# Routing a top-2 mixture of experts in half tiles: 22 tiles of 128 rows, four of them shared by two experts, in place of 25

## The chip, the cores and the metric

The kernel runs on one core of a Trainium2 chip. Times are device microseconds (us) of one launch, as the median of several runs; the profile is one further execution, with its own time.

## The reference, cut to what matters

A patch embedding, one attention layer with sigmoid weights, and a feed-forward layer with eight experts, of which every token uses two. The change is in the routed experts:

```python
scores = jax.nn.softmax(xf @ gate_w.T, axis=-1)        # 1152 tokens, 8 experts
_, idx = lax.top_k(scores + gate_b, 2)
w = jnp.take_along_axis(scores, idx, axis=-1)
rw = jnp.zeros((T, E)).at[jnp.arange(T)[:, None], idx].add(w)
h = jax.nn.silu((einsum('td,edh->teh', xf, w1) + b1) * (einsum('td,edh->teh', xf, w3) + b3))
oe = einsum('teh,ehd->ted', h, w2) + b2                # D = 256, H = 352
y = einsum('te,ted->td', rw, oe)                       # + one shared expert, layer norm
```

## The kernel before, in words

Everything is written out by hand: each engine has one program, and semaphores set the order between them.

Embedding and attention come first. In attention, TensorE works on parts of its array: the product with the values (`attend`, L1189) puts four heads on four groups of 32 columns (output partitions 0, 32, 64, 96), and the scores (L1164) use two halves of 64 rows and two halves of 64 columns. Between them stand ordinary transposes on the whole array (`to_tokens`, L1174).

Then the routing is worked out on VectorE (`find_slots`, `find_experts`), with instructions that mostly wait for the one before (`link`), while TensorE runs the shared expert (`shared_up` L1297, `shared_down` L1316). Every expert's rows are rounded up to whole tiles of P = 128 rows, so 2304 (token, expert) pairs need at most R = (2304 - 8) // 128 + 8 = 25 tiles, whatever the data; all 25 are always run. A tile belongs to one expert, whose number is read from `eid` into a register.

Tile r then goes through: a gather by GpSimd (`xg`, L537), two transposes (`x_transpose`, L1227), the up projections (`up`: w3 in full fp32, L1239, which the engine runs as two passes per matmul; w1 as six products of halves `w1_hi`, `w1_lo`, `x_hi`, `x_lo`, L1243 to L1249), biases added and product taken on VectorE (`gate`, L932 and L942), silu on ScalarE (L711), three transposes (`hid_transpose`, L1258), the down projection (`down`, L1271, fp32), a copy (`keep_y`, L949) and a scatter by GpSimd (L545). TensorE's `step(r)` runs `up(r)`, `x_transpose(r + 1)`, `hid_transpose(r - 1)` and `down(r - 2)`. Steps 4 to 23 are a loop whose body is two steps.

All weights of all experts lie in SBUF, w1 only as its two halves. The biases b1 and b3 of all experts are loaded once, by SyncE, onto all partitions (L430, `b13`). SyncE does nothing between that and the last scatter.

Of the kernel before, what the change touches and what calls it, by code (L numbers as in the profile page):

```python
# [13 lines left out]
P = 128  # L14
# [4 lines left out]
def vit_layer(nc, wp_T, small, w1, b1, w3, b3, w2, b2, sw1, sw3, sw2, sb2, out):  # L19
# [32 lines left out]
    R = (TOP * TOK - E) // P + E  # L52
# [16 lines left out]
    with ExitStack() as ctx:  # L69
# [48 lines left out]
        tile_at = sb("tile_at", [P, R])  # L118
        code_b = sb("code_b", [P, TOP * NT], BF16)
# [137 lines left out]
        rbias_loaded = sem("rbias_loaded")  # L257
# [80 lines left out]
        LOOP0 = 4  # L338
        LOOP1 = R - 1
# [44 lines left out]
        def _(sp):  # L384
# [374 lines left out]
        def _(dve):  # L759
# [166 lines left out]
            def gate(r, u):  # L926
                e = dve.value_load(eid[0:1, bass.ds(r, 1)], min_val=0, max_val=E - 1)
# [3 lines left out]
                for i, (dst, done) in enumerate(((up1, up1_ready), (up3, up3_ready))):  # L931
                    v.tensor_tensor(dst, ps_lo[:, u * 2 + i, 0:HID], b13[:, bass.ds(e * H2 + i * HID, HID)],  # L932
# [41 lines left out]
            def find_slots():  # L974
                dve.wait_ge(prefix_done, 1)
                link(v.tensor_scalar(count_i[:, :], ps_hi[:, 2, NT * E:NT * E + E], float(P - 1), None, ALU.add))
                link(v.tensor_scalar(room[:, :], count_i[:, :], -P, None, ALU.bitwise_and))
                link(v.tensor_tensor(cmp_c[:, :, :], room[:, :].unsqueeze(1).broadcast_to([P, E, E]),
                                     tri_i[:, :, :], ALU.mult))
                link(v.tensor_reduce(sstart[:, :], cmp_c[:, :, :], AX.X, ALU.add))  # L980
                link(v.tensor_tensor(place[:, :, :], ps_hi[:, 2, 0:NT * E].rearrange("p (t e) -> p t e", e=E),
                                     sstart[:, :].unsqueeze(1).broadcast_to([P, NT, E]), ALU.add))
# [516 lines left out]
```

## Time and profile before

| | |
|---|---|
| median of 3 runs | 222.78 us (222.33 to 223.65) |
| the profiled execution | 223.68 us, of which the span from first to last instruction is 221.9 us |
| busy, share of the span | TensorE 93%, VectorE 57%, ScalarE 48%, GpSimd 42% |
| granted TensorE clock, mean | 0.989 of 2.4 GHz |
| bytes moved by DMA | 28.63 MB, mean 129 GB/s |

Read it from the busiest engine down: where TensorE has no gap over a stretch, that stretch costs what TensorE has to do in it.

### The profile page before, as it was taken

The numbers are of one execution on the slowest core, as the hardware profiler recorded it, in microseconds if no ns is written. First come the engines' busy times: TensorE is split into PE (matmuls) and PEld (weight loads), VectorE is DVE, ScalarE is ACT, GpSimd is POOL, SyncE is SP. The second block draws the span as 40 slices with busy tenths as digits, with TensorE's granted clock in tenths as the row PEclk, the third lists the DMA queues.
The fourth block names the chain that finished last, engine by engine and source line by source line (L and its number), as shares of the span: only waits on it lengthen the run. The fifth ranks groups of instructions, "written<-read, shape, count | busy, mean of one in ns | idle before, by whom it ended". The sixth has DMA issues, their size and how long they took to land.

```text
span 221.9 us, 5675 instructions
## 1 busy us (share of the span) xinstructions
PE 207.5 (93%) x1834; PEld 166.3 (75%) x1835; DVE 126.2 (57%) x366; ACT 106.4 (48%) x241; POOL 92.2 (42%) x132
## 2 busy tenths in 40 slices
PE   8889989998999999999999999999999999999770
PEld 7889866776766557776888888888888888887550
DVE  2789445454448879745464654645646556341672
ACT  5857697665562533144673443444435444321041
POOL 7700297666671000322355444554554533331061
PEclk9999999999999999999999999999999999999995
DMA  6999736565448860100122222122122221012934
GB/s 185 357 372 369 245 85 183 140 173 154 133 135 278 277 242 0 47 27 24 47 74 72 71 58 81 50 71 71 49 69 71 61 81 47 24 70 75 324 124 146
DMA packets 20103, 28.63 MB, mean 129 GB/s; under 512 B 2002, under 2 KB 16563, under 8 KB 20083
## 3 DMA queue, kind: packets, MB, share of 16 engines
q1 hardware_dynamic: 17684, 21.82, 30.4%
q0 software_dynamic: 2400, 6.56, 9.6%
q8 instruction: 12, 0.20, 0.4%
q14 instruction: 7, 0.06, 0.1%
HBM read 22.74 MB, written 5.64 MB: 128 GB/s over the span
## 4 chain that ended last, share of the span: by engine, by line
PE 68%; issue 9%; POOL 9%; DVE 7%; DMA 3%; ACT 1%; SPq 0%; DVEq 0%; POOLq 0%
PE ps_hi L1271 15%; PE ps_lo L1239 13%; PE ps_lo L1297 6%; PE ps_lo L1249 4%; PE ps_hi L1316 4%; PE ps_lo L1243 4%; PE ps_lo L1245 4%; PE ps_hi L1258 4%; POOL w_lo L517 3%; PE ps_hi L1189 3%; PE ps_lo L1164 2%; PE ps_hi L1227 2%; DMA yg<-y_rows 2%; PE ps_hi L1174 2%; PE ps_hi L1215 2%
## 5 line engine op out<-in xcount | busy, mean ns | idle before, releaser
L537 POOL DMA_INDIRECT xg<-h_rows,idx x25 | 24.4, 975 | 57.8 <-PE ps_hi L1227 36.7
L932 DVE TENSOR_TENSOR work<-ps_lo,scratch 128x352 f32<-128x352 f32 x50 | 23.9, 520 | 42.2 <-PE ps_lo L1249 42.2
L1271 PE MATMUL ps_hi<-w2s,hidT 128*128 x150 | 36.4, 380 | 0.0
L545 POOL DMA_INDIRECT y_rows<-yb,dest x25 | 24.7, 986 | 25.6 <-DVE yb L949 25.6
L1239 PE MATMUL ps_lo<-w3s,xT 128*128 x100 | 33.8, 459 | 0.4 <-ACT xT L703 0.4
L1271 PEld LDWEIGHTS ps_hi<-w2s,hidT 128*128 128x128 f32 x150 | 26.8, 191 | 2.7
L703 ACT ACTIVATE xT<-ps_hi 128x256 f32<-128x256 f32 x25 | 9.6, 382 | 36.1 <-PE ps_hi L1227 36.1
L1297 PE MATMUL ps_lo<-h1T,sw 128*128 128x384 f32 (+1 forms) x72 | 25.5, 493 | 0.3 <-DVE work L960 0.3
L598 ACT ACTIVATE scratch<-ps_lo 36x576 f32<-36x576 f32 x32 | 20.6, 645 | 10.5 <-PE ps_lo L1164 10.0
L1239 PEld LDWEIGHTS ps_lo<-w3s,xT 128*128 128x128 f32 x100 | 18.7, 189 | 7.2 <-issue 0.6
L1243 PE MATMUL ps_lo<-w_lo,x_hi 128*128 x50 | 22.8, 457 | 0.0
L711 ACT ACTIVATE work<-work 128x352 f32<-128x352 f32 x25 | 12.4, 496 | 16.1 <-DVE work L942 16.1
L1297 PEld LDWEIGHTS ps_lo<-h1T,sw 128*128 128x128 f32 (+1 forms) x72 | 12.4, 181 | 8.4 <-issue 3.0
L1245 PE MATMUL ps_lo<-w_hi,x_hi 128*128 x50 | 16.0, 321 | 0.0
L517 POOL TENSOR_TENSOR w_lo<-w1s,w_hi 128x352 fp32r<-128x352 f32 x16 | 14.5, 939 | 0.1
L827 DVE TENSOR_TENSOR scratch<-ps_hi,small_t 128x128 f32<-128x128 f32 x32 | 7.7, 282 | 10.2 <-PE ps_hi L1174 10.2
L667 ACT ACTIVATE work<-ps_lo,small_t 128x384 f32<-128x384 f32 (+1 forms) x9 | 5.2, 578 | 17.2 <-PE ps_lo L1297 17.2
L942 DVE TENSOR_TENSOR work<-work 128x352 f32<-128x352 f32 x25 | 13.0, 519 | 0.2
L949 DVE COPY yb<-ps_hi 128x256 f32<-128x256 f32 x25 | 10.5, 422 | 3.4 <-PE ps_hi L1271 3.4
L1258 PE MATMUL ps_hi<-ident,work 128*128 128x128 f32 (+1 forms) x75 | 12.3, 273 | 0.0
L1189 PE MATMUL ps_hi<-scratch 128*32 128x72 f32 x512 | 11.4, 229 | 0.8 <-ACT scratch L598 0.6
L1249 PE MATMUL ps_lo<-w_hi,x_lo 128*128 x50 | 12.2, 325 | 0.0
(187 smaller groups left out, 413.6 us busy)
## 6 DMA issues: line engine op xcount, KB each, us to landing
w1s<-in_w SPq DMA_DIRECT2D x8, 352.0 KB, 9.1
w3s<-in_w SPq DMA_DIRECT2D x8, 352.0 KB
scratch<-in_b SPq DMA_DIRECT2D x2, 1408.0 KB, 9.0
yg<-y_rows SPq DMA_DIRECT2D x9, 256.0 KB, 5.3
w2s<-in_w SPq DMA_DIRECT2D x8, 256.0 KB
wp<-in_wp_T SPq DMA_DIRECT2D x2, 864.0 KB, 8.1
wp<-in_wp_T SPq DMA_DIRECT2D x6, 272.0 KB, 4.6
h_rows<-resid SPq DMA_DIRECT2D x9, 128.0 KB, 2.1
```

The lines of the kernel that those rows point to most:

```text
L517: nc.gpsimd.tensor_tensor(w1_lo[:, at], w1s[:, at], w1_hi[:, at], ALU.subtract).then_inc(w1_lo_ready, 1)
L537: nc.gpsimd.indirect_dma_start(out=xg[:, r % 2, :], out_offset=None, in_=h1_dram, in_offset=bass.IndirectOffsetOnAxis(ap=idx[:, r:r + 1], ...
L545: nc.gpsimd.indirect_dma_start(out=y_dram, out_offset=bass.IndirectOffsetOnAxis(ap=dest[:, r:r + 1], axis=0), in_=yb[:, r % 2, :], in_offs ...
L598: nc.scalar.activation(att[u][keys, :, queries].rearrange("k (p x) q -> k p x q", p=PAIRS), ps_lo[keys, PAIRS * u:PAIRS * (u + 1), 0:C * H ...
L932: v.tensor_tensor(dst, ps_lo[:, u * 2 + i, 0:HID], b13[:, bass.ds(e * H2 + i * HID, HID)], ALU.add).then_inc(done, 1)
L1239: mm(ps_lo[:, u * 2 + 1, 0:HID], xT[:, u, c * P:(c + 1) * P], w3s[:, c, bass.ds(e * HID, HID)], start=(c == 0), stop=(c == C - 1))
L1243: mm(ps_lo[:, u * 2, 0:HID], x_hi[:, u, c * P:(c + 1) * P], w1_lo[:, bass.ds(e * C * HID + c * HID, HID)], start=(c == 0), stop=False)
L1245: mm(ps_lo[:, u * 2, 0:HID], x_hi[:, u, c * P:(c + 1) * P], w1_hi[:, bass.ds(e * C * HID + c * HID, HID)], start=False, stop=False)
L1249: last = mm(ps_lo[:, u * 2, 0:HID], x_lo[:, u, c * P:(c + 1) * P], w1_hi[:, bass.ds(e * C * HID + c * HID, HID)], start=False, stop=(c == ...
L1258: last = nc.tensor.transpose(ps_hi[0:m, 1, j * P:(j + 1) * P], hid[:, u, s:s + m], ident[:, :])
L1271: last = mm(routed_y_bank(r), hidT[0:m, u, j, :], w2s[0:m, j, bass.ds(e * D, D)], start=(j == 0), stop=(j == NHC - 1))
L1297: last = mm(ps_lo[0:rows, 2 * u + j, 0:GT], sw13[:, c, at:at + rows], h1T[:, c, g * GT:(g + 1) * GT], start=(c == 0), stop=(c == C - 1))
```

## The change

Each expert's rows are rounded up to half tiles of 64 rows. The whole pairs of halves of an expert are full tiles as before (`PURE` = 18), and the left-over halves, at most one for each expert, are paired into `MIXES` = 4 mixed tiles, whose rows 0 to 63 belong to one expert and 64 to 127 to another. R falls from 25 to 22. The loop body is now four steps, the second a mixed tile (5, 9, 13, 17), and runs four times.

A mixed tile does each product twice, once for either half of its rows, each onto its own 64 columns of the array. The second expert's w3 and both experts' w1, in full fp32, are loaded from HBM for each mixed tile, and the second expert's w2 is copied from `w2s`; all of it by SyncE. The biases are no longer loaded at once: for every tile SyncE reads the expert of either half into a register and loads a row of `b13` onto 64 partitions, twice.

```diff
-    R = (TOP * TOK - E) // P + E
+    HALF = P // 2
+    R = -(-((TOP * TOK - E) // HALF + E) // 2)
+    MIXES = E // 2
+    LOOP0, BODY, MIX_AT = 4, 4, 1
...
-            sp.wait_ge(av_done, NA)
-            for i, b in enumerate((b1, b3)):
-                sp.dma_start(b13[:, 0:E * H2].rearrange("p (e x) -> p e x", e=E)[:, :, i * HID:(i + 1) * HID],
-                             b.partition_broadcast(P)).then_inc(rbias_loaded, 16)
+            def load_biases(n):
+                if n >= 2:
+                    sp.wait_ge(bg_loaded[n % 2], 16 * 2 * (n // 2))
+                    sp.wait_ge(up3_ready, n - 1)
+                for a in (0, HALF):
+                    e = sp.value_load(eid[a:a + 1, n:n + 1], min_val=0, max_val=E - 1)
+                    sp.dma_start(bg[a:a + HALF, n % 2, :],
+                                 b13[bass.ds(e, 1), :].partition_broadcast(HALF)).then_inc(bg_loaded[n % 2], 16)
...
+                if i:
+                    sp.wait_ge(mm1_done, MIX_POS[i - 1] + 1)
+                for at, w, x in ((mix_w1[:, 0], w1, own), (mix_w1[:, 1], w1, e), (mix_w3[:, :, :], w3, e)):
+                    sp.dma_start(at, w[bass.ds(x, 1)].rearrange("o (c p) n -> p (o c) n", p=P)).then_inc(mix_up_loaded, 16)
+                if i:
+                    sp.wait_ge(mm2_done, SF + MIX_POS[i - 1] + 1)
+                sp.dma_start(mix_w2[:, 0:NHC - 1, :], w2s[:, 0:NHC - 1, bass.ds(e * D, D)]).then_inc(mix_down_loaded, 16)
...
+            for n in range(R):
+                load_biases(n)
+                if n == 1:
+                    load_mixed(0)
+                elif n + 1 - BODY in MIX_POS[:MIXES - 1]:
+                    load_mixed(MIX_POS.index(n + 1 - BODY) + 1)
...
+                def halves(bank, c, own, other):
+                    for at, w in ((0, own), (HALF, other)):
+                        last = mm(ps_lo[at:at + HALF, bank, 0:HID], xT[:, u, c * P + at:c * P + at + HALF], w,
+                                  start=(c == 0), stop=(c == C - 1))
+                    return last
+                if mixed is not None:
+                    for c in range(C):
+                        halves(u * 2 + 1, c, w3s[:, c, bass.ds(e * HID, HID)], mix_w3[:, c, :])
+                    for c in range(C):
+                        last = halves(u * 2, c, mix_w1[:, 0, c, :], mix_w1[:, 1, c, :])
```

TensorE's `up` of one step before, inside the loop, from its second w3 product on (a row is an instruction, written out<-in; an fp32 product is one row here and two passes on the engine):

```order
L1239 ISA
L1239 MATMUL ps_lo<-w3s,xT 128x352
L1243 ISA [waits x_hi_ready]
L1243 MATMUL ps_lo<-w_lo,x_hi 128x352
L1245 REGISTER_ALU
L1245 MATMUL ps_lo<-w_hi,x_hi 128x352
L1243 ISA
L1243 MATMUL ps_lo<-w_lo,x_hi 128x352
L1245 REGISTER_ALU
L1245 MATMUL ps_lo<-w_hi,x_hi 128x352
L1249 MATMUL ps_lo<-w_hi,x_lo 128x352 [waits x_lo_ready]
L1249 MATMUL ps_lo<-w_hi,x_lo 128x352
```

The `up` of a mixed step, in the same place of the loop now:

```order
L1303 REGISTER_ALU [waits gated_ready,xT_ready]
L1307 ISA [waits mix_up_loaded]
L1307 MATMUL ps_lo<-w3s,xT 64x352
L1307 MATMUL ps_lo<-mix_w,xT 64x352
L1307 ISA
L1307 MATMUL ps_lo<-w3s,xT 64x352
L1307 MATMUL ps_lo<-mix_w,xT 64x352 x5
```

The two products of w3 and the six of halves of w1 have become eight fp32 products of 64 rows, which alternate between the two column halves, and all of them stand behind the wait for the loaded weights. In the same way the three down products of a mixed tile have become six of 64 rows, behind a wait for the copied w2.

SyncE's queue between the stores of h1 and the reading of the results held only two loads before:

```order
L426 DMA h_rows<-resid 128x256 [waits h1_ready] x9
L430 DMA scratch<-in_b 128x8x352 [waits av_done]
L430 DMA scratch<-in_b 128x8x352
L437 DMA yg<-y_rows 128x512 [waits y_stored1,y_stored0]
L437 DMA yg<-y_rows 128x512 x8
```

Now it holds two loads for each tile, and five more for each mixed one; here from the end of tile 8's biases to tile 9's:

```order
L460 TENSOR_LOAD eid
L460 ISA x2
L461 TENSOR_LOAD eid
L461 ISA x2
L465 ISA [waits mm1_done]
L465 DMA mix_w<-in_w 128x2x352
L465 ISA
L465 DMA mix_w<-in_w 128x2x352 x2
L468 ISA [waits mm2_done]
L468 DMA mix_w<-w2s 128x2x256
L469 ISA
L469 DMA mix_w<-w2s 97x256
```

Tile 9's biases stand behind the wait for the down projection of tile 5.

VectorE's `find_slots` had five instructions up to `place`:

```order
L976 TENSOR_SCALAR count_i<-ps_hi 128x8 [waits prefix_done]
L977 TENSOR_SCALAR room<-count_i 128x8 [waits dve_chain]
L978 TENSOR_TENSOR cmp_c<-room,tri_i 128x64 [waits dve_chain]
L980 TENSOR_REDUCE sstart<-cmp_c 128x8 [waits dve_chain]
L981 TENSOR_TENSOR place<-ps_hi,sstart 128x72 [waits dve_chain]
```

It has twelve now:

```order
L1030 TENSOR_SCALAR count_i<-ps_hi 128x8 [waits prefix_done]
L1031 TENSOR_SCALAR room<-count_i 128x8 [waits dve_chain]
L1032 TENSOR_SCALAR room<-count_i 128x8
L1033 TENSOR_TENSOR tables<-room,tri_i 128x128 [waits dve_chain]
L1035 TENSOR_REDUCE sstart<-tables 128x16 [waits dve_chain]
L1037 TENSOR_TENSOR tend<-sstart,room 128x16 [waits dve_chain]
L1038 TENSOR_SCALAR mixed_at<-tend 128x1 [waits dve_chain]
L1039 SCALAR_TENSOR_TENSOR jump<-sstart,mixed_at,tend 128x8 [waits dve_chain]
L1041 TENSOR_TENSOR tables<-ps_hi,room 128x72 [waits dve_chain]
L1043 TENSOR_TENSOR place<-ps_hi,sstart 128x72
L1045 TENSOR_TENSOR tables<-tables,jump 128x72 [waits dve_chain]
L1047 TENSOR_TENSOR place<-place,tables 128x72 [waits dve_chain]
```

VectorE also fills `tile_at` with five small instructions and two ahead of them, in place of one (L794), before the embedding's third chunk.

## Rows read from the trace of the kernel before

**Rows 1.** The page: busy time by engine, granted clock in 40 slices, DMA rate.

```profile
PE 207.5 (93%) x1834; PEld 166.3 (75%) x1835; DVE 126.2 (57%) x366; ACT 106.4 (48%) x241; POOL 92.2 (42%) x132
PEclk9999999999999999999999999999999999999995
GB/s 185 357 372 369 245 85 183 140 173 154 133 135 278 277 242 0 47 27 24 47 74 72 71 58 81 50 71 71 49 69 71 61 81 47 24 70 75 324 124 146
```

**Rows 2.** Stretches: us, busy by engine (instructions), granted clock, DMA share, GB/s.

```profile
136.10:160.06 23.96, 23.96 (x127) 20.32 (x127) 13.17 (x31) 10.36 (x30) 11.73 (x13) 1.00 0.21 66
106.50:186.40 79.90, 79.90 (x423) 67.79 (x421) 43.87 (x101) 36.87 (x108) 39.15 (x40) 1.00 0.21 65
```

**Rows 3.** The chain that ended last: start us, us, what; one step.

```profile
136.10 1.18 PE ps_lo L1239 x4
137.92 0.32 PE ps_lo L1249 x2
138.46 0.33 PE ps_hi L1258 x3
138.79 1.30 PE ps_hi L1271 x6
140.09 1.19 PE ps_lo L1239 x4
```

**Rows 4.** TensorE's timeline, one step: start us, us, what.

```profile
163.89 1.35 PE L1239 MATMUL ps_lo<-w3s,xT 128*128 x4
...
166.04 0.38 PE L1227 MATMUL ps_hi<-ident,xg 128*128 128x128 f32 x2
166.25 0.49 PE L1258 MATMUL ps_hi<-ident,work 128*128 128x128 f32 x3
```

**Rows 5.** TensorE's timeline in attention.

```profile
60.01 0.71 PE L1189 MATMUL ps_hi<-scratch 128*32 128x72 f32 x32
60.64 0.31 PE L1157 MATMUL ps_lo<-mask_bf,ident_bf 64*36 64x288 bf16 x4
60.78 0.66 PE L1164 MATMUL ps_lo<-scratch,hT_all 64*36 64x144 f32 x16
61.37 0.44 PE L1174 MATMUL ps_hi<-ident,hT_all 128*128 128x128 f32 x2
61.74 0.71 PE L1189 MATMUL ps_hi<-scratch 128*32 128x72 f32 x32
```

**Rows 6.** VectorE and TensorE while the slots are found.

```profile
79.80 0.17 DVE L976 TENSOR_SCALAR count_i<-ps_hi 128x8 int32<-128x8 f32 x1 [0.28 <-PE ps_hi L1332]
80.99 0.31 DVE L983 TENSOR_TENSOR tmp<-hot,place 128x144 f32<-128x144 f32 x1
83.70 0.61 DVE L960 SCALAR_TENSOR_TENSOR work<-ps_lo,small_t,work 128x384 f32<-128x384 f32 x1
84.23 3.01 DVE L1008 TENSOR_SCALAR scratch<-iota_b,lo_f 128x128 bf16<-128x128 bf16 x18
84.87 2.74 PE L1297 MATMUL ps_lo<-h1T,sw 128*128 128x384 f32 x8
87.45 0.82 PE L1355 MATMUL ps_hi<-scratch 128*128 128x75 bf16 x18
```

**Rows 7.** The instructions that read `eid`: ns min/median/max, first and last start us.

```profile
L927 DVEq TENSOR_LOAD <-eid x25: 300/306/550, 99.5 to 192.2; - x25
```

**Rows 8.** SyncE's issues (timeline), and DMA issues with KB and us to landing.

```profile
38.65 0.37 SPq L402 DMA_DIRECT2D w3s<-in_w  x1
40.79 0.47 SPq L407 DMA_DIRECT2D w2s<-in_w  x1
w1s<-in_w SPq DMA_DIRECT2D x8, 352.0 KB, 9.1
h_rows<-resid SPq DMA_DIRECT2D x9, 128.0 KB, 2.1
xg<-h_rows,idx POOLq DMA_INDIRECT x25, 3.0
```

**Rows 9.** One tile around the gate, on VectorE, ScalarE, GpSimd and TensorE.

```profile
150.38 0.96 DVE L932 TENSOR_TENSOR work<-ps_lo,scratch 128x352 f32<-128x352 f32 x2 [1.73 <-PE ps_lo L1249]
151.20 0.97 POOL L537 DMA_INDIRECT xg<-h_rows,idx  x1 [1.28 <-PE ps_hi L1227]
152.24 0.50 ACT L711 ACTIVATE work<-work 128x352 f32<-128x352 f32 x1 [0.50 <-DVE work L942]
154.27 0.49 PE L1258 MATMUL ps_hi<-ident,work 128*128 128x128 f32 x3
158.06 0.38 PE L1227 MATMUL ps_hi<-ident,xg 128*128 128x128 f32 x2
```

**Rows 10.** VectorE before the embedding's third chunk.

```profile
15.48 2.03 DVE L772 TENSOR_TENSOR first_lo<-wp,first_hi 128x864 fp32r<-128x864 f32 x2 [0.74 <-ACT first_hi L638]
```

More of the change, by code:

```diff
@@ L50, in vit_layer @@
     DT = 3
-    R = (TOP * TOK - E) // P + E
+    HALF = P // 2
+    R = -(-((TOP * TOK - E) // HALF + E) // 2)
+    MIXES = E // 2
+    PURE = R - MIXES
+    LOOP0, BODY, MIX_AT = 4, 4, 1
+    LOOP1 = LOOP0 + BODY * MIXES
+    MIX_POS = [LOOP0 + BODY * i + MIX_AT for i in range(MIXES)]
+    PURE_POS = [n for n in range(R) if n not in MIX_POS]
+    SLOT = [PURE + MIX_POS.index(n) if n in MIX_POS else PURE_POS.index(n) for n in range(R)]
     MIXED = (0, 1, 4)
@@ L256, in vit_layer @@
         ones_ready = sem("ones_ready")
-        rbias_loaded = sem("rbias_loaded")
+        bg_loaded = [sem(f"bg_loaded{i}") for i in range(2)]
+        mix_up_loaded = sem("mix_up_loaded")
+        mix_down_loaded = sem("mix_down_loaded")
         pool_chain = sem("pool_chain")
@@ L975, in find_slots @@
                 dve.wait_ge(prefix_done, 1)
[L976 to L980, printed above, removed]
@@ new lines, in find_slots @@
+                link(v.scalar_tensor_tensor(out=jump[:, :], in0=sstart[:, 1, :], scalar=mixed_at[:, :],
+                                            in1=tend[:, 0, :], op0=ALU.add, op1=ALU.subtract))
+                v.tensor_tensor(over[:, :, :], before_own, room[:, 0, :].unsqueeze(1).broadcast_to([P, NT, E]),
+                                ALU.is_ge)
+                link(v.tensor_tensor(place[:, :, :], before_own,
+                                     sstart[:, 0, :].unsqueeze(1).broadcast_to([P, NT, E]), ALU.add))
@@ L983, in find_slots @@
+                link(v.tensor_tensor(over[:, :, :], over[:, :, :],
+                                     jump[:, :].unsqueeze(1).broadcast_to([P, NT, E]), ALU.mult))
+                link(v.tensor_tensor(place[:, :, :], place[:, :, :], over[:, :, :], ALU.add))
                 link(v.tensor_tensor(tmp[:, :, :, :], hot[:, :, :, :],
@@ L1259, in hid_transpose, with down @@
                 last.then_inc(htr_done, 1)
-            def down(r, u):
+            def down(r, u, mixed=None):
                 e = pe.value_load(eid[0:1, bass.ds(r, 1)], min_val=0, max_val=E - 1)
@@ L1269, in down, with step @@
                     pe.wait_ge(y_ready, SF + r)
+                if mixed is not None:
+                    pe.wait_ge(mix_down_loaded, mixed * 8)
                 for j, m in enumerate(ROWS):
-                    last = mm(routed_y_bank(r), hidT[0:m, u, j, :], w2s[0:m, j, bass.ds(e * D, D)],
-                              start=(j == 0), stop=(j == NHC - 1))
+                    own, start, stop = w2s[0:m, j, bass.ds(e * D, D)], j == 0, j == NHC - 1
+                    if mixed is None:
+                        last = mm(routed_y_bank(r), hidT[0:m, u, j, :], own, start=start, stop=stop)
+                    else:
+                        mm(routed_y_bank(r)[0:HALF, :], hidT[0:m, u, j, 0:HALF], own, start=start, stop=stop)
+                        last = mm(routed_y_bank(r)[HALF:P, :], hidT[0:m, u, j, HALF:P], mix_w2[0:m, j, :],
+                                  start=start, stop=stop)
                 last.then_inc(mm2_done, 1)
-            def step(r, u):
-                up(r, u)
+            def step(r, u, mix_up=None, mix_down=None):
+                up(r, u, mix_up)
                 if not isinstance(r, int) or r + 1 < R:
@@ L1281, in step @@
                 if not isinstance(r, int) or r >= 2:
-                    down(r - 2, u)
+                    down(r - 2, u, mix_down)
             def shared_up(i, halves=(0, 1)):
@@ L1425, in _ @@
                 step(r, r % 2)
-            with pe.Fori(LOOP0, LOOP1 - 1, 2) as r:
-                step(r, 0)
-                step(r + 1, 1)
+            with pe.Fori(LOOP0, LOOP1 - BODY + 1, BODY) as r:
+                for k in range(BODY):
+                    step(r + k, k % 2, r if k == MIX_AT else None, r if k == MIX_AT + 2 else None)
             for r in range(LOOP1, R):
@@ L1486 @@
         ], axis=1),
-        **{n: a["ffn_" + n] for n in _IN[2:]},
+        "b13": np.concatenate([a["ffn_b1"], a["ffn_b3"]], axis=1),
+        **{n: a["ffn_" + n] for n in _IN[2:] if n != "b13"},
     }
```

96 lines of the change are left out of this document (66 added, 30 removed).

## The prediction

> **What bounds the kernel now.** I read the page first, then stretches, then the chain of work that ended last. TensorE is busy for 93% of the span at the full clock (9 of 10 in every slice but the last) [rows 1]. In the routed loop it has no gap at all: 79.90 us busy in 79.90 us, and six steps take 23.96 us, which is 3.99 us a step [rows 2]. The other engines are busy for 55% of that stretch or less. The chain runs through TensorE alone there: a step repeats its 1.18 us of w3 after 3.99 us [rows 3]. So a step costs what TensorE has to do in it, and the parts are: `up` 2.15 us (163.89 to 166.04), two transposes 0.21, three transposes 0.33 [rows 4], and `down` 1.30 for six passes [rows 3]. Of `up`, w3 is 1.18 us for four passes, 0.295 us each over 352 columns; `down` has 0.217 us a pass over 256 columns. Both are 0.84 to 0.85 ns a column and pass.
>
> **Removed: three steps.** R = (2304 - 8) // 128 + 8 = 25 becomes (35 + 8) halves, rounded up to 22 tiles. 3 x 3.99 = **-11.98 us**. It is static, so the data does not matter. The ends of the loop and the sum of the outputs are as before.
>
> **Changed: four mixed steps.** `up` becomes eight fp32 products of 64 rows, 16 passes of 0.295 us; `down` 12 passes of 0.217. How far the two column halves overlap decides the case. If not at all: 4.72 + 2.60 us. If fully: 2.36 + 1.30.
> No 64-column half with 352 columns is in the trace, but attention has near relatives. 32 passes of 72 columns on four column groups start at 60.01 and the next group at 60.64: 0.63 us [rows 5], where 32 x 72 x 0.85 ns = 1.95 us would pass one at a time. That is 3.1 times faster of 4 at most. And 16 passes of 144 columns on two row halves and two column halves take 0.59 us (60.78 to 61.37) [rows 5] in place of 1.95: 3.3 times. Row halves alone give at most 2, so column halves overlap too. The alternation of the two is the same as in the new code.
> What is missing to 4 looks like a fixed price at the edge of a section. The 32 passes lack 0.63 - 0.49 = 0.14 us to the full overlap, and the two ordinary transposes behind the scores take 0.37 us (61.37 to 61.74) [rows 5] where two such take 0.21 in a step [rows 4]: 0.16 us. So I put 0.30 us on each section that leaves and re-enters whole-array work; a mixed tile has two, since the transposes stand between. Here a rule agrees in kind: the Trainium skill (TensorEngine Tiling (Array Packing), Key Properties) says that changing the tiling mode drains the engine.
> A mixed step is then 2.36 + 0.21 + 0.33 + 1.30 + 0.60 = 4.80 us, **+0.81**, and four are **+3.2 us**. Lower bound: no edge price, +0.21 each, 0.8. Upper bound of this mechanism: the 3.1 of 4 as an efficiency on the long passes too: 7.32 / (2 x 0.77) + 0.54 = 5.3 us, +1.3 each, 5.2.
>
> **Added ahead of the routed steps.** In `find_slots`, five instructions from the first (79.80) to `tmp` (80.99) take 1.19 us [rows 6], so about 0.24 us for a waiting one. Seven are added, two of which do not wait and cost about 0.1; with slightly wider operands I count 5 x 0.24 + 2 x 0.12 = 1.45 us, less 0.1 for tables of 22 in place of 25 columns: 1.35. What stands behind it is the gate of the shared expert (83.70 to 84.31) and the 18 position tables (84.23 to 87.24) [rows 6]. TensorE's next unit starts at 84.87 and thus has 0.5 us of cover; the product that finds the tokens starts at 87.45, 0.2 us after the tables end [rows 6]. So TensorE comes 1.35 - 0.2 = **+1.2 us** late there and nothing behind it gives that back, since TensorE goes on without a gap. Bounds: 0.9 (shorter instructions) to 1.6. Without any cover it would be 1.35.
> The fill of `tile_at` is six instructions more on VectorE, about 0.8 us by the same prices, 0.4 of it the two that wait; VectorE idles 0.74 us behind it for ScalarE [rows 10]. Taken as nothing, at most 0.15.
>
> **Added on SyncE and the DMA engines.** For each tile two register reads and two loads of 64 x 2.8 KB. Reading `eid` is 0.306 us on VectorE [rows 7]; with the instructions behind it I take 0.4. An issue takes 0.37 to 0.47 us [rows 8] for 256 and 96 pieces; I take 0.3 for 64. That makes 1.4 us a tile of a 4 us step. Tile n's biases may go when `gate(n - 2)` has added its second bias. With T(n) the start of step n, that is T(n - 2) + 3.3 (`up` 2.15, a gap of 0.16, two additions of 0.96 [rows 9]). They land 1.4 + 2.1 us later (128 KB took 2.1 [rows 8]), at T(n - 2) + 6.8, and are wanted at T(n - 2) + 10.3. Hidden by 3.5 us.
> Where a mixed tile's load stands in the queue it is tighter. For tile 9: released at T(6) + 3.3; biases of 8, 1.4; two reads, 0.8; the first large load goes at T(6) + 5.5. Three loads are 1.08 MB, 2.9 us at the page's best rate of 372 GB/s [rows 1]. With a fixed 1.75 us (2.1 less the transfer of 128 KB) and 0.7 for a gather and a scatter between, they have landed at T(6) + 10.9. `up(9)` wants them at T(6) + 12.3, counting the mixed `down` in step 7. Hidden, by 1.4 us. Upper bound: the 9.1 us to landing that w1 took at the start, with the DMA engines nearly full [rows 8]: 3 us late, on each of three tiles. I take nothing, since the loop's DMA share is 0.21 [rows 2] and the start's is not like it.
> By a page the reads are dearer: the Trainium skill (DMA: Bandwidth & Descriptors, Latency and other measured facts) has a floor of about 600 ns for `tensor_load`. The row has 306 ns, so it disagrees; with four reads at 600 ns ahead of the large loads the 1.4 us of cover would be 0.6, and the sum the same.
> Behind that, SyncE waits for `down(5)` at T(8) + 0.2, issues two copies (0.84) and then tile 9's biases: landed at T(8) + 5.4, wanted at T(8) + 6.6. If they come late, silu still has 1.5 us until its transposes (152.74 to 154.27) [rows 9].
> Bytes: 0.36 MB x 22 of biases, 1.44 MB x 4 of weights, 13.7 MB over 78 us, 176 GB/s on top of 65 [rows 2]. Gathers land in 3.0 us [rows 8]; issued at 151.20, one is wanted at 158.06 [rows 9], 3.9 us later than it lands. Hidden unless it more than doubles.
> Gone: 2.8 MB of biases and VectorE's register reads, neither of which anything waited for.
>
> **Sum.** -11.98 + 3.2 + 1.2 = **-7.5 us**. The profiled execution, 223.68 us with a span of 221.9, should become 216.2 and 214.4. It lies 0.9 us above the median of the runs, so for the median I forecast 222.78 - 7.5 = **215.3 us**. The mechanism's bounds: -11.98 + 0.8 + 0.9 = -10.3 and -11.98 + 5.2 + 1.6 = -5.2: 212.5 to 217.6.
>
> **Rivals.**
> *The halves overlap only in part* (0.12). A product's two passes use the same cells, so they cannot overlap; if passes also start strictly in order, the queue A A B B A A B B overlaps only every other pass with its neighbour: (16 / 2 + 1) x 0.295 = 2.66 us for `up` and 7 x 0.217 = 1.52 for `down`. With transposes and edges 5.3 us, +1.3 each: 217.4 us. Against it: on four groups in the same order it would need 17 x 0.061 = 1.04 us, and the row has 0.63 [rows 5]. The Trainium skill (TensorE: Matmul & The Clock Gate, Part 3, The mechanism) states just that order, strict first in, first out; by that rule the row should be longer than it is.
> *The weights of a mixed tile come late* (0.09). The wait before `up(9)`, `up(13)` and `up(17)` replaces TensorE's work; tile 5's load goes before step 0. Half of the upper bound is 1.5 us x 3 = 4.5: 219.8 us; all of it 224.3. It decides the sign only if it exceeds 2.5 us a tile. For it: one queue, with a wait for TensorE in its middle.
> *The halves run one after the other* (0.07), the case on the other side: a mixed step is 4.72 + 2.60 + 0.54 = 7.9 us, 8.5 with edges, +3.9 to +4.5 each; -11.98 + 1.2 + 15.5 to 17.9 = +4.7 to +7.1: 227.5 to 229.9 us. The sign turns when a mixed step costs (11.98 - 1.2) / 4 = 2.7 us more than a plain one, 6.7 us in all. Against it stand both ratios above 2 in attention [rows 5].
> *More traffic holds up gathers or biases in every step* (0.04): from 0.5 us a step it takes 11 us and leaves +3. Against it the slack of 3.9 and 3.5 us.
> *The time hardly changes* (0.02): several of these in part.
> Remaining for the forecast: 0.66.
>
> **How the numbers follow.** Faster by over 0.5%: the forecast, the partial overlap and nearly all late weights, 0.86. Within 0.5% (about what a measurement of this kernel can tell from no change): 0.04. Slower: the serial halves and traffic, with a little of the late weights, 0.10. The range takes the forecast and the partial overlap, and of the late weights those up to some 1.7 us a tile: 212.5 to 220.5.
>
> **What would show it.** The stretch of four steps of the loop should be 3 x 3.99 + 4.80 = 16.8 us, with TensorE without a gap. The 16 passes of a mixed `up` should take about 2.4 to 2.7 us from start to start, the 12 of `down` 1.3 to 1.6. TensorE's product of tokens should start at about 88.7. The table of waits should show none of TensorE for `mix_w`, none of VectorE for `bg`. A `up` of 4.7 us, or waits for DMA ahead of L1307 in the changed kernel, would make the prediction wrong.

## The result, and the profile after

| | before | after |
|---|---|---|
| median | 222.75 us (222.33 to 223.65, 4 runs) | 245.11 us (243.42 to 245.9, 4 runs) |
| the profiled execution | 223.68 us, span 221.9 | 244.46 us, span 242.7 |
| mean granted clock | 0.989 | 0.956 |

The kernel became slower: the ratio is 1.0987 [1.0915, 1.106]. The forecast was 215.3 us (212.5 to 220.5), with a chance of 0.86 for faster. The sum missed by 29.8 us. Some executions of a kernel fall into a slower state, with a lower granted clock; ratios leave them out, medians and ranges hold them.

The page of the kernel after, the lines that answer to [rows 1]:

```profile
PE 209.1 (86%) x1819; PEld 156.2 (64%) x1820; DVE 121.9 (50%) x363; ACT 101.5 (42%) x226; POOL 87.1 (36%) x126
PEclk9999999999999999999599997999979997999996
```

TensorE is busy for 86% in place of 93, and the granted clock has four dents ahead of its end. The table of waits (us in total, times, longest) names what stops it:

```profile
DVE work L986 <- DMA bg<-in_b: 37.9, 4, 9.9
PE ps_lo L1329 <- DVE x_lo L977: 10.4, 4, 4.8
PE ps_lo L1307 <- DMA mix_w<-in_w: 7.9, 3, 2.9
```

The first and the third are the rows that the prediction said must not be there: VectorE waits for `bg`, TensorE for `mix_w`. The first two come from one stall. VectorE works in order; while it waits for the biases of a tile (L986 is `gate`), the `x_lo` of the next tile stands behind it, and TensorE needs that for L1329. VectorE's timeline shows the waits of tiles 2 and 9 (in brackets the idle time ahead, and its releaser); those of tiles 13 and 17 are 9.90 and 9.66 us:

```profile
115.42 0.96 DVE L986 TENSOR_TENSOR work<-ps_lo,bg 128x352 f32<-128x352 f32 x2 [9.20 <-DMA bg<-in_b]
152.67 0.96 DVE L986 TENSOR_TENSOR work<-ps_lo,bg 128x352 f32<-128x352 f32 x2 [9.15 <-DMA bg<-in_b]
```

TensorE's timeline over the first stall, one undisturbed turn, and the second stall (only the first instructions of a part are shown; 109.92 starts step 3, 126.05 the mixed step 5, 145.66 the mixed step 9):

```profile
109.92 1.35 PE L1319 MATMUL ps_lo<-w3s,xT 128*128 x4
...
116.77 0.96 PE L1329 MATMUL ps_lo<-w_hi,x_lo 128*128 x2 [4.85 <-DVE x_lo L977]
...
121.45 1.86 PE L1319 MATMUL ps_lo<-w3s,xT 128*128 x4
...
126.05 0.51 PE L1307 MATMUL ps_lo<-w3s,xT 128*64 x1
126.06 0.51 PE L1307 MATMUL ps_lo<-mix_w,xT 128*64 128x352 f32 x1
...
128.57 0.44 PE L1291 MATMUL ps_hi<-ident,xg 128*128 128x128 f32 x2
...
130.47 1.35 PE L1319 MATMUL ps_lo<-w3s,xT 128*128 x4
...
137.26 0.43 PE L1357 MATMUL ps_hi<-w2s,hidT 128*64 x1
...
138.71 1.45 PE L1319 MATMUL ps_lo<-w3s,xT 128*128 x4
...
145.66 0.51 PE L1307 MATMUL ps_lo<-w3s,xT 128*64 x1 [2.69 <-DMA mix_w<-in_w]
```

Where nothing is late, all is as forecast: the sixteen passes of a mixed `up` take 128.57 - 126.05 = 2.52 us, the twelve of `down` 138.71 - 137.26 = 1.45. The rest is stalls. Step 3 takes 121.45 - 109.92 = 11.53 us in place of 4, and step 4 takes 126.05 - 121.45 = 4.60. Only 4.85 us of the 7.5 lost in step 3 is a wait: behind it the two passes of L1329 take 0.96 us, where the same two take 0.49 in step 4 (at 123.79). The stretches say why; as in [rows 2], a line gives its us, the busy us of TensorE, its weight loads, VectorE, ScalarE and GpSimd, then the granted clock, the DMA share and GB/s:

```profile
109.92:121.45 11.53, 6.68 (x22) 4.98 (x21) 3.88 (x9) 3.74 (x12) 2.19 (x2) 0.75 0.34 104
126.05:138.71 12.66, 12.66 (x77) 9.14 (x76) 6.78 (x16) 5.20 (x15) 6.05 (x7) 1.00 0.50 148
145.66:151.77 6.11, 6.11 (x27) 3.27 (x28) 0.00 (x0) 1.24 (x4) 0.71 (x1) 0.72 0.45 144
147.00:148.00 1.00, 1.00 (x8) 0.33 (x6) 0.00 (x0) 0.00 (x0) 0.00 (x0) 0.50 0.59 167
```

With a stall the granted clock falls to 0.50 for some microseconds, the 1.2 GHz level: in the first one from 116 us on, just before TensorE resumes at 116.77, in the second within the 1.4 us after it has resumed at 145.66. Mixed step 9 has no gap and yet takes 6.11 us, where mixed step 5 took 130.47 - 126.05 = 4.42. So a stall is paid about one and a half times.

What is late is SyncE, and its own timeline shows it (start, us from the first issue to the end of the last, line, count):

```profile
101.70 1.51 SPq L465 DMA_DIRECT2D mix_w<-in_w  x3
...
104.24 0.80 SPq L469 DMA_DIRECT2D mix_w<-w2s  x1
106.65 5.59 SPq L455 DMA_DIRECT2D bg<-in_b  x4
...
139.22 1.50 SPq L465 DMA_DIRECT2D mix_w<-in_w  x3
...
141.73 0.75 SPq L469 DMA_DIRECT2D mix_w<-w2s  x1
144.12 2.25 SPq L455 DMA_DIRECT2D bg<-in_b  x2
...
162.04 1.47 SPq L465 DMA_DIRECT2D mix_w<-in_w  x3
...
166.93 17.10 SPq L455 DMA_DIRECT2D bg<-in_b  x8
...
185.95 1.49 SPq L465 DMA_DIRECT2D mix_w<-in_w  x3
```

Four bias loads back to back take 5.59 us, so one takes (5.59 - 0.47) / 3 = 1.71 us, and a tile 3.4 us in place of the 1.4 of the forecast. Eight of them are 13.7 us. From the first load of mixed weights to the next bias load it is 166.93 - 162.04 = 4.9 us more, and the two register reads ahead of the weights come on top. What a turn holds in all follows from its length and from SyncE's waits. It takes 22.8 and 23.9 us (139.22 to 162.04 to 185.95), and in the first of them (139.22 to 162.04) SyncE waits once, for VectorE to add the biases whose buffer it wants to fill again:

```profile
SPq L452 <- DVE work L986: 3.7, 1, 3.7
```

In the second it waits 4.6 us. That leaves 19.1 and 19.3 us of issuing, in a turn of four steps that TensorE can do in 16.8. The wait itself is a consequence: VectorE comes late to tile 9's biases because these land late, and SyncE, which may fill only two buffers, then starts late on tile 11's. And tile 9's second bias load was issued at about 145.9 (144.12 + 2.25 - 0.47) but used at 152.67: it took 6.8 us to land, while half of all took 3.2 or less. The instructions of `load_biases`, min, median and max in ns, and the time from issue to landing:

```profile
L454 SPq TENSOR_LOAD <-eid x44: 436/708/1089, 92.9 to 210.0; - x44
L455 SPq DMA_DIRECT2D bg<-in_b x44: 468/469/599, 93.9 to 211.2; - x44
DMA to landing us min/median/max: 3.0/3.2/7.4
```

### The profile page after: what moved, and what is told of

It reads as the page before. It is cut to its first block and busy times, and to the rows that moved or that the text cites. A ratio compares the mean times of both kernels' runs of the same rounds, so it can differ in the third digit from the quotient of the medians.

```text
span 242.7 us, 5683 instructions
## 1 busy us (share of the span) xinstructions
PE 209.1 (86%) x1819; PEld 156.2 (64%) x1820; DVE 121.9 (50%) x363; ACT 101.5 (42%) x226; POOL 87.1 (36%) x126
## 5 line engine op out<-in xcount | busy, mean ns | idle before, releaser
L986 DVE TENSOR_TENSOR work<-ps_lo,bg 128x352 f32<-128x352 f32 x44 | 21.0, 520 | 62.5 <-DMA bg<-in_b 37.9
L582 POOL DMA_INDIRECT xg<-h_rows,idx x22 | 22.1, 1005 | 64.0 <-PE ps_hi L1291 40.3
L590 POOL DMA_INDIRECT y_rows<-yb,dest x22 | 21.7, 987 | 46.3 <-DVE yb L1003 34.4
L1355 PE MATMUL ps_hi<-w2s,hidT 128*128 (+1 forms) x108 | 29.2, 411 | 0.9 <-issue 0.9
L1319 PE MATMUL ps_lo<-w3s,xT 128*128 x72 | 25.3, 473 | 0.4 <-ACT xT L748 0.4
L643 ACT ACTIVATE scratch<-ps_lo 36x576 f32<-36x576 f32 x32 | 20.7, 645 | 10.4 <-PE ps_lo L1228 10.0
L1355 PEld LDWEIGHTS ps_hi<-w2s,hidT 128*128 128x128 f32 (+1 forms) x108 | 21.0, 207 | 4.6 <-issue 2.2
L1329 PE MATMUL ps_lo<-w_hi,x_lo 128*128 x36 | 10.3, 370 | 10.4 <-DVE x_lo L977 10.4
L1319 PEld LDWEIGHTS ps_lo<-w3s,xT 128*128 128x128 f32 x72 | 13.5, 195 | 7.0 <-issue 2.6
L1323 PE MATMUL ps_lo<-w_lo,x_hi 128*128 x36 | 16.4, 456 | 0.0
L1329 PEld LDWEIGHTS ps_lo<-w_hi,x_lo 128*128 128x128 f32 x36 | 6.6, 208 | 11.6 <-DVE x_lo L977 11.6
L1307 PE MATMUL ps_lo<-w3s,xT 128*64 x16 | 6.1, 507 | 7.9 <-DMA mix_w<-in_w 7.9
```

The costliest lines, as they stand in the source:

```text
L582: nc.gpsimd.indirect_dma_start(out=xg[:, r % 2, :], out_offset=None, in_=h1_dram, in_offset=bass.IndirectOffsetOnAxis(ap=idx[:, SLOT[r]:SL ...
L590: nc.gpsimd.indirect_dma_start(out=y_dram, out_offset=bass.IndirectOffsetOnAxis(ap=dest[:, SLOT[r]:SLOT[r] + 1], axis=0), in_=yb[:, r % 2, ...
L643: nc.scalar.activation(att[u][keys, :, queries].rearrange("k (p x) q -> k p x q", p=PAIRS), ps_lo[keys, PAIRS * u:PAIRS * (u + 1), 0:C * H ...
L986: v.tensor_tensor(dst, ps_lo[:, u * 2 + i, 0:HID], bg[:, u, i * HID:(i + 1) * HID], ALU.add).then_inc(done, 1)
L1319: mm(ps_lo[:, u * 2 + 1, 0:HID], xT[:, u, c * P:(c + 1) * P], w3s[:, c, bass.ds(e * HID, HID)], start=(c == 0), stop=(c == C - 1))
L1323: mm(ps_lo[:, u * 2, 0:HID], x_hi[:, u, c * P:(c + 1) * P], w1_lo[:, bass.ds(e * C * HID + c * HID, HID)], start=(c == 0), stop=False)
```

## The experiments

The theory after these views has three parts: **rate** (SyncE needs some 19 us for a turn of 16.8), **landing** (the copy of 97 rows of w2 holds up the bias loads issued behind it) and **order** (weights and copies stand ahead of biases that are wanted sooner). The rivals are TensorE's mixed work itself, and traffic as such.

### The first four kernels (before: 223.11 us on the same chip)

**e1_split97: the copy of 97 rows as 96 and 1**

```diff
-                sp.dma_start(mix_w2[0:TAIL + 1, NHC - 1, :],
-                             w2s[0:TAIL + 1, NHC - 1, bass.ds(e * D, D)]).then_inc(mix_down_loaded, 16)
+                sp.dma_start(mix_w2[0:TAIL, NHC - 1, :],
+                             w2s[0:TAIL, NHC - 1, bass.ds(e * D, D)]).then_inc(mix_down_loaded, 16)
+                sp.dma_start(mix_w2[TAIL:TAIL + 1, NHC - 1, :],
+                             w2s[TAIL:TAIL + 1, NHC - 1, bass.ds(e * D, D)]).then_inc(mix_down_loaded, 16)
...
```

> Only the copy of 97 rows of w2 (96 rows of weights and the bias row) is issued as two copies, of 96 rows and of one. Theory 1 (the 97 rows are not divided over the 16 DMA engines, and what is queued behind them waits): the biases behind it land in about 3.2 us in place of 7.4, VectorE's 37.9 us of waits for them fall under 12, and the time falls from 245 to between 222 and 232 us. Theory 2 (SyncE issues too slowly: 1.7 us for each bias load, 18 us for four steps of 16.8): one issue more makes it no better, 243 to 248 us. Theory 3 (the DMA engines are full with the added bytes): no change either, 245.

Measured: 233.09 us (231.0 to 234.24), ratio 1.0477 [1.0431, 1.0523]; 12.0 us faster than the change, for one DMA more. Its waits, and the landing of its bias loads:

```profile
DVE work L988 <- DMA bg<-in_b: 15.2, 4, 6.0
PE ps_lo L1309 <- DMA mix_w<-in_w: 7.5, 3, 2.5
```

```profile
DMA to landing us min/median/max: 2.9/3.1/4.2
```

The longest landing fell from 7.4 to 4.2 us and the biases' waits from 37.9 to 15.2; the weights are as late as before. Time and waits both stay just above what was expected of the landing alone (222 to 232 us, waits under 12). A turn still takes 20.7 and 21.2 us, and SyncE waits for only 1.7 and 1.6 of them: it issues for 19.0 and 19.6. Landing is one cause, and not the only one.

**e2_mixed_once: mixed weights loaded for tile 5 alone.** The later mixed tiles compute with the weights loaded for tile 5; SyncE's mixed loads in the loop are gone, the 44 bias loads stay.

```diff
                 if n == 1:
                     load_mixed(0)
-                elif n + 1 - BODY in MIX_POS[:MIXES - 1]:
-                    load_mixed(MIX_POS.index(n + 1 - BODY) + 1)
...
```

> The weights of mixed tiles are loaded for tile 5 alone, and tiles 9, 13 and 17 use the same ones: 4.3 MB less, and no copy in the queue behind step 2; the bias loads are all kept. All theories lose three of the four stalls; what is left is the stall of tile 2 and SyncE's rate of bias loads. If the rate of bias loads alone (3.4 us a tile) is harmless, 220 to 225 us, with one wait of VectorE for biases of about 9 us; if it is a bound by itself, waits for biases stay in many steps and the time is over 228.

Measured: 223.83 us (222.02 to 227.01), ratio 1.0014 [0.9986, 1.0043]. The profiled execution took 227.01 us. One stall is left, at tile 2:

```profile
DVE work L984 <- DMA bg<-in_b: 9.4, 1, 9.4
PE ps_lo L1327 <- DVE x_lo L975: 4.7, 1, 4.7
```

3.4 us of bias loads in a step of 4 us are harmless by themselves; of a turn of 16.8 us they leave 3.1, too little for the weights. The one stall sits where tile 5's weights stand between the biases of tiles 1 and 2.

**e3_biases_once: biases loaded for tiles 0 and 1 alone.** The other tiles add the biases of these.

```diff
-                load_biases(n)
+                if n < 2:
+                    load_biases(n)
...
```

> Biases are loaded for tiles 0 and 1 alone and all later tiles use those; the loads for mixed tiles are kept as they are. This shows what the mixed tiles cost without the bias loads. Theory 1 and 2: nothing that anybody waits for early stands behind the copies, SyncE is free, 214 to 219 us, which is the sum of the prediction. Theory 3: 5.8 MB in bursts still delay the mixed weights, waits for mix_w of 2 us or more stay on each of three tiles, 222 us or more.

Measured: 216.56 us (216.46 to 217.69), ratio 0.9734 [0.9692, 0.9776]. No wait of TensorE or VectorE for a DMA in the loop, and two turns of it take 33.68 us, 16.84 each, with TensorE busy throughout:

```profile
121.13:154.81 33.68, 33.68 (x194) 24.86 (x193) 17.73 (x41) 13.85 (x40) 15.66 (x16) 1.00 0.46 147
```

So the loads of 1.44 MB for a mixed tile, 97-row copy included, cost TensorE nothing when no bias load competes with them, and TensorE's part of the forecast stands: 16.84 us a turn where 16.8 was forecast, and 216.56 us in all where it was 215.3. The rival of the mixed work itself falls.

**e4_full_biases: e1, and for a full tile one register read and one bias load onto 128 partitions**

```diff
-                for a in (0, HALF):
+                m = HALF if n in MIX_POS else P
+                for a in range(0, P, m):
                     e = sp.value_load(eid[a:a + 1, n:n + 1], min_val=0, max_val=E - 1)
-                    sp.dma_start(bg[a:a + HALF, n % 2, :],
-                                 b13[bass.ds(e, 1), :].partition_broadcast(HALF)).then_inc(bg_loaded[n % 2], 16)
+                    sp.dma_start(bg[a:a + m, n % 2, :],
+                                 b13[bass.ds(e, 1), :].partition_broadcast(m)).then_inc(bg_loaded[n % 2], 16)
...
```

> The split copy of the first kernel, and one register read and one load of 128 partitions of biases for a full tile in place of two; mixed tiles keep two. SyncE's work for four steps falls from about 18 to about 13 us. Theory 2: this is what counts, 215 to 220 us, and the split alone does little. Theory 1: most is already gained by the split, and this adds under 5 us. The bytes are the same as before it, so by theory 3 nothing changes.

Measured: 221.64 us (220.79 to 224.42), ratio 0.9949 [0.9915, 0.9984]; 11.5 us faster than e1. The same bytes reach `bg`; only the number of reads and issues fell, from 44 to 26. The gain is over the 5 us that was expected if landing is the cause, and 221.64 us lies above the 215 to 220 expected if it is the rate, by which the split alone would have done little: neither is the whole. A turn takes 18.0 and 17.4 us (first large load to first large load, 128.94, 146.97, 164.40 in its timeline); SyncE waits for 4.7 and 4.4 us of it and so issues for 13. Two waits remain:

```profile
DVE work L996 <- DMA bg<-in_b: 12.2, 4, 4.5
PE ps_lo L1317 <- DMA mix_w<-in_w: 1.7, 2, 0.9
```

Three of VectorE's four are at tiles 9, 13 and 17, whose biases stand behind the burst of weights for the same tile. Rate is a cause, traffic as such is not.

### The next four (before: 222.79 us)

**e5_landing: e3 with a spare copy of 96 rows, timed by SyncE.** SyncE waits for the large copy, issues 96 rows, waits until they have landed, and then issues the 97.

```diff
...
+                sp.dma_start(spare_w2[0:TAIL, :],
+                             w2s[0:TAIL, NHC - 1, bass.ds(e * D, D)]).then_inc(rows96_loaded, 16)
+                sp.wait_ge(rows96_loaded, 16 * (i + 1))
                 sp.dma_start(mix_w2[0:TAIL + 1, NHC - 1, :],
...
```

> The kernel with biases for tiles 0 and 1 alone, with the tail copy of w2 measured by itself: for each mixed tile, after the large copy has landed, 96 rows are copied to a spare buffer, and when they have landed the 97 rows are copied as before, each with a semaphore of its own, so that the profile gives their time to landing. 96 rows of 1 KB divide by 16 and 97 do not. Theory 1: 96 rows land in 2 to 2.5 us and 97 rows in 5 us or more, since one DMA engine moves them all. If it is only the queue that is full, both land within 0.5 us of each other.

Measured: 218.97 us, one run. The 96 rows were issued at 108.53 and SyncE went on at 110.72: 2.2 us. Nobody waited right behind the 97 rows, so the profile has no landing for them, and this run leaves that half open; e9 measures it.

**e6_once_split: e2 and the split of e1 together**

> Mixed weights for tile 5 alone, as in the second kernel, and its copy split into 96 rows and one. The second kernel had a single wait for biases left, 9.4 us at tile 2, behind that copy. If the split is what frees it, the wait falls under 5.5 us, and the time from 223.8 to between 218 and 221 us. If the wait is because SyncE is busy with tile 5's loads until 105 us, it stays above 5.5 us and the time above 221.

Measured: 221.48 us (218.94 to 224.24), ratio 0.9916 [0.9878, 0.9954], 2.4 us faster than e2.

```profile
DVE work L986 <- DMA bg<-in_b: 9.8, 3, 6.0
```

At tile 2 the wait fell from 9.4 to 6.0 us, above the 5.5 that was the limit set for the split alone. The 3.4 us belong to the 97 rows; the 6.0 that stay are SyncE, which is at tile 5's loads until 105 us. The other two waits, 0.9 and 2.9 us, are at tiles 3 and 4.

**e7_reordered: e4 with the mixed loads moved back in SyncE's queue.** `load_mixed` is cut in two. The weights for `up` go behind the biases of the second tile after the last mixed one, so that what they wait for is over; the copies for `down` go behind those of the fifth.

```diff
+            UP_AFTER = [1] + [p + 2 for p in MIX_POS[:-1]]
+            DOWN_AFTER = [3] + [p + 5 for p in MIX_POS[:-1]]
             for n in range(R):
                 load_biases(n)
-                if n == 1:
-                    load_mixed(0)
-                elif n + 1 - BODY in MIX_POS[:MIXES - 1]:
-                    load_mixed(MIX_POS.index(n + 1 - BODY) + 1)
+                if n in UP_AFTER:
+                    load_mixed_up(UP_AFTER.index(n))
+                if n in DOWN_AFTER:
+                    load_mixed_down(DOWN_AFTER.index(n))
...
```

> The fourth kernel (split copy, one load of biases for a full tile) with another order in SyncE's queue: the three loads of w1 and w3 for the next mixed tile go two tiles earlier, behind the biases of tile m + 2 (m the mixed tile before), and the copies of w2, with their wait for down, go behind the biases of tile m + 5. SyncE's work is the same but for one more register read. If what is left of the loss (221.6 to 216.6 us) is the wait inside the queue and the burst ahead of the mixed tile's biases, this gives 215.5 to 218 us, with no wait for mix_w and under 2 us of waits for biases. If it is SyncE's rate or the bytes, it stays at 220 or more.

Measured: 216.23 us (215.66 to 219.03), ratio 0.9738 [0.9666, 0.981]: faster than both kernels, and 5.4 us faster than e4. One wait for biases is left, 2.7 us where under 2 was expected, none for `mix_w`, and TensorE has no gap over 72 us at the full clock:

```profile
DVE work L1002 <- DMA bg<-in_b: 2.7, 1, 2.7
```

```profile
118.00:190.00 72.00, 72.00 (x409) 54.10 (x406) 36.95 (x85) 28.69 (x83) 31.16 (x32) 1.00 0.67 199
```

The DMA engines move 199 GB/s there, three times the 65 of before [rows 2].

**e8_reorder_only: the change with the order of e7 alone.** The 97-row copy and two bias loads a tile are kept.

> The changed kernel with that order in SyncE's queue and nothing else: the copy of 97 rows and two loads of biases for every tile stay. Rate theory: SyncE still needs about 18.5 us for four steps of 16.8 and falls behind by 1.7 us each, 228 to 240 us. If the order alone were the cause, 216 to 219 us.

Measured: 234.69 us (232.72 to 235.68), ratio 1.0498 [1.0429, 1.0566].

```profile
DVE work L992 <- DMA bg<-in_b: 39.1, 10, 6.4
PE ps_hi L1363 <- DMA mix_w<-w2s: 7.2, 3, 3.0
```

In another order the same shortage comes out as ten waits in place of four, with turns of 21.6 us, of which SyncE waits for only 1.8 and 1.6: it issues for 19.8 and 20.0, more than TensorE's 16.8. The order helps by 10 us, but it does not make up for a queue that is full.

### The last two (before: 222.5 us)

**e9_doses: the landing of copies of 96, 97, 112 and 127 rows.** As in e3, biases are loaded for tiles 0 and 1 alone. Behind the large copy SyncE now waits for each copy before it issues the next.

```diff
...
+                sp.wait_ge(mix_down_loaded, 16 * (i + 1))
                 sp.dma_start(mix_w2[0:TAIL + 1, NHC - 1, :],
-                             w2s[0:TAIL + 1, NHC - 1, bass.ds(e * D, D)]).then_inc(mix_down_loaded, 16)
+                             w2s[0:TAIL + 1, NHC - 1, bass.ds(e * D, D)]).then_inc(rows97_loaded, 16)
+                sp.wait_ge(rows97_loaded, 16 * (i + 1))
+                m = (96, 127, 112, 97)[i]
+                sp.dma_start(spare_w2[0:m, :], w2s[0:m, 0, bass.ds(e * D, D)]).then_inc(rows96_loaded, 16)
+                sp.wait_ge(rows96_loaded, 16 * (i + 1))
...
```

> Biases are loaded for tiles 0 and 1 alone (as in the kernel with biases once). Behind each mixed tile's large w2 copy SyncE now waits until it has landed, then issues the copy of 97 rows and waits until that has landed, then a spare copy of the same 256 columns from 96, 127, 112 and 97 rows in the four turns, waits for it, and ends with a single row. TensorE's work and the weights of the mixed tiles are as in the change. One-engine theory (a copy of 97 rows runs on one DMA engine alone, as does one of 127; 96 and 112 rows are spread over 16): from issue to the end of SyncE's wait 96 and 112 rows take about 2.1 us, 97 and 127 rows 4 us or more, 127 more than 97. Rival (size alone counts, the bias loads were late for another reason): all of them take 2.1 to 2.3 us.

Measured: 225.48 us, one run, in which SyncE's added waits delay weights too, so the time tells nothing here. What tells is SyncE's timeline (L474 is the copy of 97 rows, L478 the spare copy of 96, 127, 112 and 97, L480 the single row behind it):

```profile
108.89 0.80 SPq L474 DMA_DIRECT2D mix_w<-w2s  x1
115.99 0.57 SPq L478 DMA_DIRECT2D spare_w<-w2s  x1
118.11 0.54 SPq L480 DMA_DIRECT2D spare_w<-w2s  x1
...
140.42 0.62 SPq L478 DMA_DIRECT2D spare_w<-w2s  x1
148.96 0.57 SPq L480 DMA_DIRECT2D spare_w<-w2s  x1
...
165.23 0.56 SPq L478 DMA_DIRECT2D spare_w<-w2s  x1
167.52 0.54 SPq L480 DMA_DIRECT2D spare_w<-w2s  x1
...
184.87 0.62 SPq L478 DMA_DIRECT2D spare_w<-w2s  x1
192.05 0.57 SPq L480 DMA_DIRECT2D spare_w<-w2s  x1
```

From issue to the next instruction: 96 rows 2.12 us, 112 rows 2.29, 97 rows 7.10 (108.89 to 115.99) and 7.18, 127 rows 8.54; three more copies of 97 took 6.6 to 7.2. One row more than 96 costs 5 us; 30 more than 97 cost 1.4. That is the shape of a copy that only one DMA engine does, at (8.54 - 7.18) / 30 = 0.045 us a row of 1 KB. The single packets in the trace settle it. The 97 packets of 1 KB of each copy follow one another, 1.0 to 1.1 in flight on average, over 4.4 to 5.4 us, at a median of 0.046 us each; the 127 take 6.5 us in the same way. The 96 packets lie within 0.52 us, 10.7 in flight on average, and the 112 within 0.70. The Trainium skill (DMA: Bandwidth & Descriptors, Why a DMA increments its semaphore by 16 and not by 1) states the rule that fits: a DMA runs on the largest number of engines up to 16 that divides the slowest dimension of its source and of its destination. By it, 112 or 96 rows go over 16 engines, while 97 and 127, both primes, go over one. The trace agrees in all four sizes. That size alone counts is refuted.

**e10_reordered97: e7 with the copy of 97 rows put back**

> The fastest kernel so far (one register read and one load of biases for full tiles, weights and w2 copies of the next mixed tile behind the biases of the second and fifth tile after the last one, 216.23 us) with one thing put back: the last copy of w2 is again one of 97 rows. One-engine theory: the bias load issued next behind the copy lands up to 3 us later; in this order that load has about 5 us in hand, so at most a few tenths per turn come through, 216 to 218 us, and the longest landing of a bias load rises from about 4 to about 7 us. Rival (every 97-row copy costs TensorE time wherever it stands, as between the change and its split, 12 us in all): 220 us or more.

Measured: 218.7 us (217.69 to 220.68), ratio 0.9823 [0.9752, 0.9893].

```profile
DVE work L1000 <- DMA bg<-in_b: 18.8, 6, 3.8
```

```profile
DMA to landing us min/median/max: 3.3/4.2/7.2
```

That is a little above the 216 to 218 expected, and below the 220 of the rival. The longest landing is back at 7.2 us, and six bias loads come up to 3.8 us late. I had expected 5 us in hand there, and there was less. But TensorE loses little: its mean clock is 0.999, and the span of the profiled executions grows from 213.9 to 217.6 us. The intervals of e7 and e10 overlap, so the size of this difference isn't settled; that it is far from the 12 us of e1 is.

## Why the prediction was wrong

**TensorE's terms were right.** Three steps fewer: R is 22. The column halves overlap: 2.52 us for `up` and 1.45 for `down`, against 2.36 and 1.30 for full overlap. A mixed tile costs 4.42 - 4.00 us in its own step and 4.24 - 4.00 (134.47 to 138.71) in the one with its `down`; in e3, where nothing is late, the step behind the `down` takes 4.19 us, 0.19 more again. Together that is +0.85 us, forecast +0.81, and a turn takes 16.84 us in e3, forecast 16.8. So a section costs about 0.32 us at its edges, forecast 0.30: some 0.15 between its own first and last pass, the rest in the work around it. The rival of partial overlap (2.66 and 1.52) is above both measured values. It also supposed that a product's two passes go one behind the other before the other half's; the trace has the other half's first pass 0.01 us behind its own first (126.05 and 126.06), and the next pair at 126.40. So the passes start as A B A B and not as A A B B, on which both this rival and the rule that the prediction held against it were worked out; whether they were queued so or the engine put them so, no run tells. The rival of serial halves (4.72 and 2.60) is far off.

**The slots were nearly right.** The instructions up to `tmp` take 2.72 us (79.75 to 82.47), 1.53 more, forecast 1.35; the product of tokens starts at 88.40, 0.95 later than before, forecast 88.7.

**The step that failed is "Added on SyncE and the DMA engines", which I costed at nothing.** The runs put 28.9 of the 29.8 us on it. In its own terms:

1. *"That makes 1.4 us a tile of a 4 us step."* It is 3.4. I took 0.3 for an issue, below the 0.37 to 0.47 of [rows 8], where 0.47 was right: that is 0.34 of the 2.0 us. The rest is the read. I priced it by VectorE's 0.31 us [rows 7]; on SyncE its median is 0.71, with 0.15 for a register instruction behind it and some 0.4 of small instructions and gaps in each 1.71 us. The Trainium skill (DMA: Bandwidth & Descriptors, Latency and other measured facts), which I set aside, has a floor of about 600 ns for `tensor_load`. That is nearer to this median than my row from another engine, but as a floor it does not hold: the shortest of the 44 reads takes 0.44 us, and 0.27 in e4.
2. *I never added up SyncE's time over a turn.* I followed single loads from release to use. 19.1 us of issuing in a turn of 16.8 can't be kept up, however early each load may start. e1 and e8, where SyncE hardly waits in turns of 20.7 to 21.6 us, show it, and so do e4, which takes SyncE's issues away, and e2, which takes the weights away.
3. *"Hidden, by 1.4 us"* (the weights of tile 9). The first large load went at T(6) + 8.75 (139.22, with T(6) = 130.47), forecast T(6) + 5.5, and the three landed 6.4 us later, forecast 5.4. Late by 2.69 us: 3.25 + 1.0, less the cover. SyncE was not behind at that point: it had waited until tile 8's biases were released, and issued the first of them at 134.76, T(6) + 4.3. The 3.25 us are the reads and issues themselves, of the biases and ahead of the weights. The rival "come late" had this price, 3 us for each of three tiles, at a chance of 0.09; it did not have what late biases cost on top.
4. *"Landed at T(8) + 5.4"* (the biases of tile 9). With T(8) = 138.71 they landed at T(8) + 14.0: issued at T(8) + 7.2, and then 6.8 us to land, since they stand behind 97 rows on one engine. I took the 2.1 us of a load of 128 rows for everything. The forecast's own terms here, 0.2 + 0.84 + 1.4 + 2.1, add up to 4.5 and not 5.4; it changes nothing.
5. *Tile 2.* I dismissed tile 5's load with "goes before step 0". It also stands ahead of tile 2's biases. That stall costs 7.5 us in step 3 and 0.6 in step 4, and 223.83 - 216.56 = 7.3 by e2 and e3.
6. *The clock.* The stall of 2.69 us cost another 1.7 us at the 1.2 GHz level, the one of 4.85 us another 2.7. The sum had no such term.

Taken apart in order, the 29.8 us are: 12.0 for the 97 rows (245.11 to 233.09), 11.5 for SyncE's issues (to 221.64), 5.4 for the order (to 216.23), and 0.9 that no run explains. The parts depend on the order: the 97 rows, put back last, cost about 2.5 us and not 12, and the new order, put in first, gives 10 us and not 5. I read this as one slack that all three share, so that each costs in full only once it is used up; no run varies the slack by itself. e7 was measured on another chip than e1 and e4, with before at 222.79 and 223.11 us.

## What to carry to other kernels

When a change puts work on an idle queue, add up everything that the queue must issue in one turn of the loop and compare it with the turn; only then ask of each load whether it is early enough. Look at the number of rows of every copy: one of 97 or 127, which no number from 2 to 16 divides, ran on one engine in e9, and in the changed kernel it held up what stands behind it. And what is wanted first goes first: prefetches and waits belong behind the small loads that are wanted sooner.

## What the runs showed of the hardware

- From the issue of a copy of 97 rows of 1 KB until SyncE goes on behind it 6.6 to 7.2 us pass, for 96 rows 2.1; for 127 rows 8.5, for 112 rows 2.3 (e9). The packets of 97 and 127 rows follow one another at 0.046 us each; of 96 rows some 11 are in flight at a time.
- SyncE's register read has a median of 0.71 us where it stands mostly behind a DMA issue (44 reads), and 0.36 us in e4, with 26 reads; why, no run tells. A bias load onto 64 partitions takes 0.469 us to issue; where most are onto 128 partitions the median is 0.35:

```profile
L458 SPq TENSOR_LOAD <-eid x26: 265/359/1148, 93.2 to 185.3; - x26
```

```profile
L459 SPq DMA_DIRECT2D bg<-in_b x26: 333/350/554, 93.8 to 180.4; - x26
```

  The first row is of e4, the second of e7.
- Two column halves of the array, fed in turns with full fp32 over 352 columns, run 16 passes in 2.52 us, where one after the other they would take 16 x 0.295 = 4.72.
- TensorE resumed at 145.66 from a wait of 2.69 us, and from 147 to 148 us its granted clock was 0.50. In e4, where its longest wait for a DMA was 0.9 us, the mean was 0.997.
